# Expert down projections two units behind, half of the L3 weights fetched early, L3 biases inside the weight rows

## The edit

TensorE now goes up(u), down(u-2), with the last two down products after the loop; the products lie in three buffers. The first eight L3 weight loads, which stood one each behind the loads of items 10 to 17, are issued in a row behind the tokens of item 3, ahead of the weight load of item 4. The L3 biases are five more columns of each L3 weight row (771 columns for 768), so their own load and the copies on GpSimd are gone, and the raw slots are 1542 columns wide. The LoRA scalings move from the L1 units into the shared expert, the LoRA builds to units 13, 18 and 23, the token offsets of VectorE are loaded one unit after their unit's product, and L3's loops on ScalarE and VectorE are unrolled. Branches for a third kind of item, F, are added; the list of items has none, so they emit nothing.

```diff
-    l2_d, w3_d, b3_d, outT_d,
+    l2_d, w3_d, outT_d,
 ):
     TOK = xT_d.shape[1]
     B, E = cond_d.shape
     S = TOK // B
     I = sh_gate_d.shape[1]
     NC = I // P
-    H3 = w3_d.shape[2] // 3
+    W3 = w3_d.shape[2]
+    H3 = W3 // 3 // P * P
     NC3 = H3 // P
     GT = 512
     NG = TOK // GT
...
-    RAW_SLOTS, SPLIT_SLOTS, X_SLOTS = 4, 3, 3
+    RAW_SLOTS, SPLIT_SLOTS, DN_SLOTS, X_SLOTS, PROD_SLOTS = 4, 3, 3, 3, 3
     ITEMS = "SSDDDSDDSDDSDDSDDDSS"
-    NB3 = 2 * NC3 + 1
...
+        BUILD_UNIT = [u for u in range(9, N_UNITS - 2) if ITEMS[unit_item[u]] == "S"] + [N_UNITS - 1]
...
-        prod_s = sb("prod_s", [P, 2, GT])
-        prod_hi = sb("prod_hi", [P, 2, GT], F32R)
-        prod_lo = sb("prod_lo", [P, 2, GT], F32R)
-
-        raw = sb("raw", [P, RAW_SLOTS, SKW])
+        prod_s = sb("prod_s", [P, PROD_SLOTS, GT])
+        prod_hi = sb("prod_hi", [P, PROD_SLOTS, GT], F32R)
+        prod_lo = sb("prod_lo", [P, PROD_SLOTS, GT], F32R)
+
+        raw = sb("raw", [P, RAW_SLOTS, 2 * W3])
...
-        assert 2 * W3 == SKW and B - W3_SLOTS == 2 * RAW_SLOTS and N_ITEMS % RAW_SLOTS == 0
-        b3 = sb("b3", [P, E, NB3])
-        batch_b3 = sb("batch_b3", [P, B, NB3])
...
-        bias3 = batch_b3[:].rearrange("p b n -> p (b n)")
+        def bias3(b, k):
+
+            w, col = w3_place(b)
+            return w[:, col + 3 * H3 + k:col + 3 * H3 + k + 1]
+
+        def bank_of(u):
+
+            return yy[:, 2 + u % 2, :]
...
-            sp.dma_start(b3[:], b3_d).then_inc(b3_in, 16)
-
+
+
+            def raw_free(i):
+
+                if ITEMS[i] == "F":
+                    sp.wait_ge(dn_lo_done, fast_units.index(item_unit[i + 1] - 1) + 1)
+                else:
+                    sp.wait_ge(ex_dn_done, item_unit[i + 1])
...
             def load_w3(b):
 
                 if b >= W3_SLOTS:
-                    sp.wait_ge(ex_dn_done, item_unit[N_ITEMS - RAW_SLOTS + (b - W3_SLOTS) // 2 + 1])
+                    raw_free(N_ITEMS - RAW_SLOTS + (b - W3_SLOTS) // 2)
                 e = sp.value_load(best_e[0:1, b:b + 1], min_val=0, max_val=E - 1)
                 t, col = w3_place(b)
                 sp.dma_start(t[:, col:col + W3], w3_d[bass.ds(e, 1)].rearrange("a p n -> p (a n)")
@@ -271,20 +286,19 @@
...
             def load_weights(i):
                 if i >= RAW_SLOTS:
-
-                    sp.wait_ge(ex_dn_done, item_unit[i - RAW_SLOTS + 1])
+                    raw_free(i - RAW_SLOTS)
                 s = item_pos[i]
                 e = sp.value_load(pos_e[0:1, s:s + 1], min_val=0, max_val=E - 1)
-                sp.dma_start(raw[:, i % RAW_SLOTS, :], skw_d[bass.ds(e, 1)].rearrange("a p n -> p (a n)")
+                sp.dma_start(raw[:, i % RAW_SLOTS, 0:SKW], skw_d[bass.ds(e, 1)].rearrange("a p n -> p (a n)")
                              ).then_inc(raw_in[i % RAW_SLOTS], 16)
...
@@ -305,8 +319,9 @@
             for i in range(2, N_ITEMS):
                 load_weights(i)
                 load_tokens(i)
-                if i >= N_ITEMS - 2 - W3_SLOTS and i < N_ITEMS - 2:
-                    load_w3(i - (N_ITEMS - 2 - W3_SLOTS))
+                if i == RAW_SLOTS - 1:
+                    for b in range(W3_SLOTS):
+                        load_w3(b)
             for b in range(W3_SLOTS, B):
                 load_w3(b)
...
-            pool.wait_ge(route_ready, 1)
-            pool.wait_ge(b3_in, 16 * N_B3)
-            with pool.Fori(0, B) as b:
-                e = pool.value_load(best_e[0:1, bass.ds(b, 1)], min_val=0, max_val=E - 1)
-                pool.tensor_copy(batch_b3[:, bass.ds(b, 1), :].rearrange("p a n -> p (a n)"),
-                                 b3[:, bass.ds(e, 1), :].rearrange("p a n -> p (a n)")).then_inc(b3_copied, 1)
...
+            for u in range(N_UNITS):
+                if u + 2 in split_units:
+                    split_lo_of(split_units.index(u + 2))
+                if u in fast_units:
+                    dn_lo_of(fast_units.index(u))
...
             def unit_down(u):
-                k, i, h = u % 2, unit_item[u], unit_half[u]
+                i, h = unit_item[u], unit_half[u]
                 rt = i % RAW_SLOTS
-                pe.wait_ge(ex_prod_done, u + 1)
+                if ITEMS[i] == "F":
+                    f = fast_units.index(u)
+                    pe.wait_ge(dn_lo_done, f + 1)
+                    pe.wait_ge(ex_lo_done, f + 1)
+                else:
+                    pe.wait_ge(ex_prod_done, u + 1)
...
                     for c in range(2):
                         ch = 2 * h + c
                         mm = pe.matmul(yy[:, i % 2, 0:2 * S], raw[:, rt, 2 * I + ch * P:2 * I + (ch + 1) * P],
-                                       prod_s[:, k, c * 2 * S:(c + 1) * 2 * S], start=(ch == 0), stop=(ch == NC - 1))
+                                       prod_s[:, u % PROD_SLOTS, c * 2 * S:(c + 1) * 2 * S], start=(ch == 0), stop=(ch == NC - 1))
                 else:
                     for c in range(NC):
-                        mm = pe.matmul(yy[:, i % 2, 0:S], raw[:, rt, 2 * I + c * P:2 * I + (c + 1) * P], prod_s[:, k, c * S:(c + 1) * S],
-                                       start=(c == 0), stop=(c == NC - 1))
+                        mm = pe.matmul(yy[:, i % 2, 0:S], raw[:, rt, 2 * I + c * P:2 * I + (c + 1) * P],
+                                       prod_s[:, u % PROD_SLOTS, c * S:(c + 1) * S], start=(c == 0), stop=(c == NC - 1))
                 mm.then_inc(ex_dn_done, 1)
 
             def lora_build(g):
@@ -595,31 +628,29 @@
                 if g == 0:
                     pe.wait_ge(l2_in, 16)
                     pe.wait_ge(sh_y_done, NG)
-                if g >= 2:
-                    pe.wait_ge(l2_w_ready, g - 1)
+                if g >= 1:
+                    pe.wait_ge(l2_w_ready, g)
                 pe.wait_ge(lora_bs_done, (g + 1) * BG)
-                pe.matmul(yy[:, 2 + g % 2, :], l2_raw[:, 1, :],
+                pe.matmul(bank_of(BUILD_UNIT[g]), l2_raw[:, 1, :],
                           lora_bs[:, g * BG:(g + 1) * BG, :].rearrange("p b o -> p (b o)"),
                           start=True, stop=True).then_inc(l2_w_done, 1)
...
             def l2_apply(g):
-                pe.wait_ge(l2_w_ready, max(g, 2) + 1)
+                pe.wait_ge(l2_w_ready, NG if g == NG - 1 else NG - 1)
                 for b in range(g * BG, (g + 1) * BG):
                     mm = pe.matmul(yy[:, g, (b % BG) * S:(b % BG + 1) * S], l2_w[:, b, :], yT[:, b * S:(b + 1) * S],
                                    start=True, stop=True)
                 mm.then_inc(l2_x_done, 1)
 
-            BUILD_AT = {17: 0, 20: 1, 23: 2}
-
             for u in range(N_UNITS):
                 unit_up(u)
-                if u == 0:
-                    shared_down(NG - 1, NC - 2)
-                    shared_down(NG - 1, NC - 1)
+                if u < 2:
+                    shared_down(NG - 1, NC - 2 + u)
                 else:
-                    unit_down(u - 1)
-                if u in BUILD_AT:
-                    lora_build(BUILD_AT[u])
+                    unit_down(u - 2)
+                if u in BUILD_UNIT[:NG - 1]:
+                    lora_build(BUILD_UNIT.index(u))
+            unit_down(N_UNITS - 2)
             unit_down(N_UNITS - 1)
             lora_build(NG - 1)
...
+            def lora_scale(b):
+                act.activation(lora_bs[:, bass.ds(b, 1), :].rearrange("p a n -> p (a n)"), l2_raw[:, 2, :], ACT.Copy,
+                               scale=cond_rep2[:, bass.ds(b, 1)]).then_inc(lora_bs_done, 1)
...
+                    if not first:
+                        lora_scale(g * BG + c - BG)
 
             shared_group(0, True)
             x1_hi(3)
+            act.wait_ge(l2_in, 16)
+            act.wait_ge(setup_dve, 2)
...
             for u in range(N_UNITS):
                 unit_gelu(u)
                 if u + 2 in split_units:
                     split_w(split_units.index(u + 2))
-                if u < B:
-                    lora_scale(u)
+                if u < 2:
+                    lora_scale(B - BG + 2 * u)
+                    lora_scale(B - BG + 2 * u + 1)
...
@@ -776,20 +829,11 @@
                 for c in range(NC3):
                     cs = slice(c * S, (c + 1) * S)
                     act.activation(silu_s[:, j % 2, cs], gu[:, j % 2, cs], ACT.Silu,
-                                   bias=bias3[:, bass.ds(b * NB3 + c, 1)]).then_inc(silu_done, 1)
-
-            def l3_group(g, first=False):
-                for j in range(BG):
-                    b = g * BG + j
-                    if not (first and j == 0):
-                        silu3(b - 1, (j - 1) % BG, first and j < 3)
+                                   bias=bias3(b, c)).then_inc(silu_done, 1)
 
             act.activation(spare[:], ident[:, 0:1], ACT.Silu)
-            act.wait_ge(b3_copied, B)
-            l3_group(0, first=True)
-            with act.Fori(1, NG) as g:
-                l3_group(g)
-            silu3(B - 1, BG - 1, False)
```

(171 more changed lines are left out.)

16 lines of the change are left out of this document (9 added, 7 removed).

## What the kernel has to compute

```python
def reference(x, cond_8, ...):
    x = x + L0(x, cond_8)   # einsum(x, sum_g cond[b,g] * weight[g] * mask) + bias, one matrix per sample
    x = x + L1(x, cond_8)   # top-2 of 8 experts per sample: w * (gelu(x@gate) * (x@up)) @ down, plus a shared expert; 128 -> 512 -> 128
    x = x + L2(x, cond_8)   # x @ W_base + b_base + 2.0 * sum_e cond[b,e] * (x @ As[e]) @ Bs[e]
    x = x + L3(x, cond_8)   # expert = argmax(cond[b]); (silu(x@Wup + bup) * (x@Wgate + bgate)) @ Wdown + bdown; 128 -> 256 -> 128
    return x
```

## Baseline

| what | us |
|---|---|
| median of 3 runs (lowest to highest) | 159.54 (159.07 to 160.04) |
| the profiled execution, its time / its span | 158.96 / 157.2 |
| TensorE busy | 153.0 (97%) |
| VectorE / ScalarE / GpSimd busy | 90.3 / 73.0 / 46.2 |
| first gate product of the L1 units, start | 45.93 |
| a unit of a double item after another, start to start | 2.30 |
| weight load of item 4 (raw<-skw_dram), issue | 52.69 |
| first gate product of unit 6 (item 4), start | 60.81 |
| TensorE weight loads, idle until ScalarE's split_hi | 2.4 in all, 4 times, at 93, 99, 107 and 117 |
| first product of L2 / of L3, start | 129.04 / 132.71 |
| one sample of L3 to the next, start to start | 1.34 |
| TensorE clock granted | 1.000 |

### Profiler output for the unedited kernel

One profiled execution on the slowest core, in us unless ns is written; L12 is line 12 of the kernel. 1 busy time (PEld: TensorE's weight loads), 2 busy tenths in 40 slices (PEclk: granted clock), 3 DMA queues, 4 the chain that ended last, 5 costly groups with the idle time before them and its releaser, 6 DMA issues.

```text
span 157.2 us, 3672 instructions
## 1 busy us (share of the span) xinstructions
PE 153.0 (97%) x1036; PEld 138.4 (88%) x1036; DVE 90.3 (57%) x209; ACT 73.0 (46%) x149; POOL 46.2 (29%) x79
## 2 busy tenths in 40 slices
PE   7999999999999999999999999999999999999993
PEld 7987878687889999999999889898989969999992
DVE  2897889958684443443443425245535357676663
ACT  3447575554555475365375144244452330644440
POOL 7069810000003645345345062415661111000000
PEclk9999999999999999999999999999999999999999
DMA  4990000007984379669788898998988489001111
GB/s 111 214 345 9 0 2 0 0 0 228 333 279 130 102 219 331 219 182 355 226 254 293 285 304 277 332 314 291 314 287 265 156 250 312 38 2 71 67 67 67
DMA packets 16033, 29.60 MB, mean 188 GB/s; under 512 B 1552, under 2 KB 10256, under 8 KB 16016
## 3 DMA queue, kind: packets, MB, share of 16 engines
q1 hardware_dynamic: 15840, 29.32, 57.4%
q10 hardware_dynamic: 176, 0.08, 0.2%
HBM read 24.67 MB, written 1.05 MB: 164 GB/s over the span
## 4 chain that ended last, share of the span: by engine, by line
PE 94%; DVE 2%; DVEq 1%; issue 1%; ACT 1%; ACTq 0%
PE yy L585 13%; PE gu L409 12%; PE gu L411 12%; PE gu L410 12%; PE gu L556 9%; PE gu L644 4%; PE yy L589 4%; PE gu L652 4%; PE yy L666 4%; PE yy L439 3%; PE gu L426 3%; PE yy L409 2%; PE yy L608 2%; PE yy L410 2%; PE yy L411 2%; PE yy L417 2%
## 5 line engine op out<-in xcount | busy, mean ns | idle before, releaser
L394 POOL TENSOR_TENSOR split_lo<-raw,split_hi 128x512 fp32r<-128x512 f32 x24 | 30.7, 1286 | 66.8 <-ACT split_hi L745 66.7
L1012 DVE TENSOR_TENSOR prod_s<-gelu_s,gu 128x512 f32<-128x512 f32 x32 | 21.9, 684 | 23.6 <-PE gu L411 13.0
L754 ACT ACTIVATE gelu_s<-gu 128x512 f32<-128x512 f32 x32 | 19.0, 595 | 33.7 <-PE gu L411 25.6
L409 PE MATMUL gu<-xd,split_hi 128*128 128x256 f32 x96 | 30.5, 317 | 0.1
L411 PE MATMUL gu<-xd,split_lo 128*128 128x256 f32 x96 | 27.2, 283 | 0.0
L410 PE MATMUL gu<-xd,split_hi 128*128 128x256 f32 x96 | 27.1, 282 | 0.0
L585 PE MATMUL yy<-prod_s,raw 128*128 128x256 f32 x96 | 24.7, 379 | 0.0
L1023 DVE SCALAR_TENSOR_TENSOR yT<-yy,pos_w,yT 128x128 f32 x32 | 11.2, 351 | 21.3 <-issue 9.3
L409 PEld LDWEIGHTS gu<-xd,split_hi 128*128 128x128 f32 x96 | 18.3, 191 | 2.7 <-ACT split_hi L745 2.4
L745 ACT ACTIVATE split_hi<-raw 128x512 fp32r<-128x512 f32 x24 | 15.0, 624 | 8.8 <-DMA raw<-skw_dram 8.8
L410 PEld LDWEIGHTS gu<-xd,split_hi 128*128 128x128 f32 x96 | 18.3, 191 | 0.4
(11 more groups left out here) (145 smaller groups left out, 240.4 us busy)
## 6 DMA issues: line engine op xcount, KB each, us to landing
raw<-skw_dram SPq DMA_DIRECT2D x20, 768.0 KB, 5.9
xd<-x_hl SPq DMA_DIRECT2D x24, 128.0 KB, 3.7
w<-w_dram SPq DMA_DIRECT2D x8, 384.0 KB, 4.3
raw<-w_dram SPq DMA_DIRECT2D x8, 384.0 KB, 3.8
xT<-xT_dram SPq DMA_DIRECT2D x4, 256.0 KB, 5.9
outT_dram<-x3T SPq DMA_DIRECT2D x3, 256.0 KB, 2.5
w<-w_dram SPq DMA_DIRECT2D x4, 128.0 KB, 2.8
xs<-xT SPq DMA_DIRECT2D x8, 64.0 KB, 5.0
```

What stands on the lines that cost most here:

```text
L394: pool.tensor_tensor(split_lo[:, t % SPLIT_SLOTS, :], raw[:, i % RAW_SLOTS, h * I:(h + 1) * I], split_hi[:, t % SPLIT_SLOTS, :].bitcast(F3 ...
L409: pe.matmul(out, w_hi, m_hi, start=start, stop=False)
L754: act.activation(gelu_s[:, u % 2, :], gu[:, u % 2, :], ACT.Gelu_apprx_tanh).then_inc(ex_gelu_done, 1)
L1012: dve.tensor_tensor(prod_s[:, u % 2, :], gelu_s[:, u % 2, :], gu[:, 2 + u % 2, :], ALU.mult).then_inc(ex_prod_done, 1)
```

## Timing with the edit

New time over old: 1.049, so slower.

| kernel | median us | lowest to highest |
|---|---|---|
| before | 159.50 | 159.07 to 160.04 |
| after | 167.37 | 166.68 to 168.02 |

The changed kernel takes 1.049 times as long (95% interval 1.043 to 1.055).

What follows compares the result with a forecast made beforehand. The prediction took TensorE as the limit where the change acts, with the arrival of weights deciding. Its terms: 159.5 - 1.0 - 0.5 + 3.1 + 1.5 = 162.6 us, range 160.3 to 164.8.

Steps and rivals of the forecast that it cites:

- The stall's size: At unit 6: eight L3 loads ahead delay item 4's weights, issued about 56.5 in place of 52.7; costs 3.1 us.
- The later release of the raw slots: L1 raw slots freed one unit later leave 6.9 to 7.4 us for about 7.8; shortfall met about twice, 1.5 us.
- The savings: Late weights removed and L2 started sooner, 1.5 us together; were only these left, the time would be 158.0 us.
- The late weights at 93 to 117 us: Weights late where L3 loads shared the queue; removing them saves TensorE an estimated 1.0 us.
- The hand-over to L2 and L3: With last token offsets loaded ahead and most of L2 freed from the last build, L2 starts 0.5 us sooner.
- the biases and the copies: L3 biases and GpSimd copies, said to be off the path; no term in the sum.

## Afterwards

### Why the kernel became slower, and why the forecast was too low

**The main cause of the 7.9 us (159.50 to 167.37) is the block of eight L3 weight loads in front of the weight load of the fifth L1 item.** SyncE's DMA issues form one queue. In the trace, that load is issued at 57.96 us (52.69 before), lands 6.8 us later, and the first unit that needs it starts at 66.85 (60.81 before): 8.6 us after the unit ahead of it, where TensorE's own pace is 2.3, so 6.3 us are lost. This block alone, put into the kernel before, makes it 166.15 us. The changed kernel with four loads ahead in place of eight takes 161.75 us. But to put the eight loads back among the items, and nothing else, leaves the changed kernel at 166.50 us: then a second cause, the order of the down products (two units behind in place of one), costs about as much as the block did. With both put back it takes 159.29 us.

The direction was forecast (162.6 us, slower), and the chain too: queue late, weights late, stall at that unit. The size was not; 167.37 us lies above the range, which ended at 164.8. Step by step:

- **The stall's size (3.1 us forecast, 6.3 measured) is the step that failed.** The forecast let the weights be issued at 56.5, land 4.5 us later and reach TensorE 2.1 us after that, for which it wrote 63.3 (its terms give 63.1). They were issued at 57.96 and took 6.8 to land; the last 2.1 were right. The issue was late by 0.5 us since the queue was through with the tokens of the fourth item at 47.84 in place of 47.3, by 0.9 because the first L3 load followed only at 48.73, and by the rest because eight loads took 1.15 us each, not 1.13. The 2.3 us of the landing are the graver error: 4.5 us was the median of a stretch of the kernel before with no L3 load in the queue (DMA engines 70% busy between 50 and 80 us), and it was used for a load right behind eight of them (95 to 99% busy). The same trace had the fitting figure: 6.3 us in the median between 80 and 117 us, where L3 loads stood among the items and the engines were about 90% busy. With the same eight issues but an eighth of the bytes the landing took 4.5 us again and the unit started at 64.17. The page "DMA: Bandwidth & Descriptors" of the Trainium skill, section "Queues, rings and completion order", says that each DMA engine takes the descriptors of one ring in order; the runs agree with that, in that the same load lands after 6.8 us behind the full block and after 4.5 behind an eighth of its bytes.
- **The clock was left out of the forecast (0 forecast, 1.3 us measured).** After the idle 6 us, the trace has the granted clock at a mean of 0.56 through that unit, almost all at 1.2 GHz, and the unit took 3.62 us in place of 2.30. With matmuls of no use filling the wait the clock stayed at 1.00 and the unit took 2.19 us. The page "TensorE: Matmul & The Clock Gate" of the Trainium skill, section "HAM oscillation — how this bites in real kernels", tells of a kernel in which waits for DMA let the clock fall so that the next tile starts cold; the trace agrees, with 0.56 in the unit behind the wait, once.
- **The later release of the raw slots (1.5 us forecast, 2.4 in this trace) was right in kind, and about right in size.** With the down products two units behind, a slot comes free a unit later. From the ninth unit's start to the last one's the changed kernel takes 59.71 us, the kernel before with the early block alone 57.31; ScalarE waits for weights eight times with the order, once without. Three other executions with the order and with no L3 load among the items (an eighth of the bytes, filler matmuls, four early loads) take 58.20 to 58.81, so 0.9 to 1.5 us, and the medians (167.37 against 166.15) say 1.2, with overlapping intervals. What the forecast did not see is how much worse the order is without the early block, at 166.50 us. There a weight load behind an L3 load takes up to 6.8 us to land, the slots have no unit to spare for it, and in the profiled execution the clock fell twice after waits of 1.87 and 2.14 us, for another 2.1 us.
- **The savings were of the forecast size, the second one for a reason that is not shown.** The late weights at 93 to 117 us were said to cost 1.0 us, and 1.0 is what the kernel before gained there when it got the early block alone. The hand-over to L2 and L3 was to gain 0.5 by token offsets loaded ahead and L2 freed from the last build: from the last unit's start to L3 took 8.84 us before and 9.11 after, with one more down product of 0.86 in it, so 0.6 was gained. But with block and order put back this stretch takes 9.02 us, with a wait of 0.78 for VectorE in it, so the gain shows only together with the order.
- **The rest of the change is neutral in sum**, as was said of the biases and the copies: without block and order the changed kernel takes 0.9992 (0.995 to 1.003) of the time before.

In the two traces the account closes. The execution before took 158.96 us. The changed kernel's first unit started 0.6 us later (46.49 against 45.93), the stall cost 6.3, the clock 1.3, the order less the late weights 1.4 (2.4 - 1.0), and the hand-over gave back 0.6: 168.0 us, against 168.02 measured. The first term is no effect of the change that any run shows, since this start lies between 45.86 and 46.70 in the other executions.

What stays open: why the landing still took 6.1 us with four loads ahead, when the last of them had landed 4.4 us before it, against 6.8 with eight. The landing does not grow in proportion to the bytes ahead. The medians also do not separate the clock's share by themselves, as the intervals with the filler (1.032 to 1.050) and without (1.043 to 1.055) overlap.

### What to carry to other kernels

A prefetch that nobody needs soon must not stand in one queue ahead of a load that somebody needs next: count both its issue time (1.15 us a load here) and what its bytes add to the landing (2.3 us here, 6.8 against 4.5). Take a landing time only from rows with the same kind of loads ahead and the DMA engines as busy as they will be, and price a wait that leaves TensorE idle for several us with the clock, which added 1.3 us to 6.3 here. Delaying a consumer that frees a buffer is paid for in the slack of the next fetch, even where TensorE's own work does not change: here about 1 us while the queue was free of other loads, and 7.2 us when it was not. And a cause that is shown by adding it alone can still be replaced by another when it is taken out alone; only both runs together tell.

### What the runs showed of the hardware

- Each of the four profiled executions in which TensorE was idle for 2 to 6 us ahead of the first unit of the fifth item shows a lower granted clock afterwards (0.56 for 3.62 us after 6.0 us; a mean of 0.989 over the span after 2.0 us), but after the 2.0 us three of four executions had 0.999 to 1.000. The changed kernel with its L3 loads among the items lost the clock twice, after 1.87 and 2.14 us of idling (0.56 and 0.62 in the units behind them). With the wait filled by matmuls the clock stayed at 1.00 in all four executions.
- The clock can fall within the wait or behind it. In the changed kernel it fell within (a mean of 0.74 over the stretch with the 6.0 us). After a wait of 3.57 us, with an eighth of the bytes, most matmuls of the next unit still started 0.12 us apart up to 65.31 us and 0.21 us apart from there on, and this unit and the one behind it together took 6.26 us in place of 4.79.
- The same 768 KB load took 4.5 us (median) to land with no L3 load in the queue and 6.3 us with a 384 KB L3 load right ahead of it in eight cases of nine, both in the kernel before.
- A row of 771 columns (3084 bytes) in place of 768 made no measurable difference to the kernel's time: the changed kernel without block and order took 0.9992 (0.995 to 1.003) of the time before.
